# Expert weights loaded per slot into a ring of six, and butterfly steps moved to other slots and tiles

## What was changed

The eight w1 are no longer loaded together. SyncE loads for each slot the expert's w1 (128 x 512) from DRAM, and its row of both biases (132 columns) from a table in SBUF, into one of six places in `context`. TensorE, ScalarE and VectorE read the slot's place by a constant address, so the copy by VectorE and the register loads for w1 and the biases go. A slot's load waits until the slot six before it has left VectorE and the slot two before it has landed. Eight butterfly steps move into every second slot from 14 to 28; none is beside slots from 30 on and tiles 0 to 8 of the last attention; after each tile from 9 on come four and later five, and the remaining steps after the last tile.

```diff
+        weight_ring = context[:, 0:WEIGHT_RING * (HID + BW)].rearrange("p (n f) -> p n f", f=HID + BW)
...
@@ block.sync
-                sp.dma_start(moe_w1.rearrange("d (e f) -> d e f", e=NE), A["L2_ffn_w1"].rearrange("e d f -> d e f")
-                             ).then_inc(S("w_exp"), 16)
...
                 sp.wait_ge(S("t_s2"), 2 * 2 * NT)
+                sp.wait_ge(S("R_b1"), 1)
+                sp.wait_ge(S("w_moe"), 16 * 4)
                 for s_no in range(NS):
...
                     row = sp.value_load(row_int[0:1, s_no:s_no + 1], min_val=0, max_val=ROWS - P)
                     sp.dma_start(slot_x[:, s_no % RING, :], expert_rows[bass.ds(row, P), :]
                                  ).then_inc(S(f"q_out_slot_in{s_no % 2}"), 16)
+                    past(sp, "G_yo", s_no - WEIGHT_RING + 1)
+                    past(sp, f"w1_in{s_no % 2}", 32 * (s_no // 2))
+                    e = sp.value_load(expert_int[0:1, s_no:s_no + 1], min_val=0, max_val=NE - 1)
+                    sp.dma_start(slot_w1(s_no), A["L2_ffn_w1"][bass.ds(e, 1)].rearrange("e d f -> (e d) f")
+                                 ).then_inc(S(f"w1_in{s_no % 2}"), 16)
+                    sp.dma_start(weight_ring[:, s_no % WEIGHT_RING, HID:HID + BW],
+                                 moe_b[:, bass.ds(e, 1), :].rearrange("p e f -> p (e f)")
+                                 ).then_inc(S(f"w1_in{s_no % 2}"), 16)
...
@@ block.gpsimd
+            def butterfly_begins():
                 pool.wait_ge(S("w_f3"), 16 * 2)
                 pool.wait_ge(S("con_T"), 1)
-                pool.wait_ge(S("R_gate"), PARTS)
+                pool.wait_ge(S("R_slots"), PARTS)
+                for c in range(4):
+                    pool.wait_ge(S(f"scattered_{c}"), 16 * QT * PARTS)
                 butterfly_weights(0)
                 butterfly_weights(1)
...
-                    for _ in range(0 if v in (7, 12, 18) else 3 if k < 2 * STAGES else 4):
-                        if k < 12 * STAGES:
-                            butterfly_step(k)
-                            k += 1
+                    elif v > 8:
+                        butterfly_steps(4 if n_butterfly < 6 * STAGES else 5)
+                butterfly_steps(12 * STAGES)
...
+                    elif s_no == 12:
+                        butterfly_begins()
...
+                    elif 14 <= s_no < RETURN_FROM and s_no % 2 == 0:
+                        butterfly_steps(1)
...
@@ block.scalar
-                        e = act.value_load(expert_int[0:1, t:t + 1], min_val=0, max_val=NE - 1)
...
-                                               ACT.Gelu_apprx_tanh, bias=moe_b1[:, bass.ds(e * NC + c, 1)])
+                                               ACT.Gelu_apprx_tanh, bias=slot_b1(t, c))
...
@@ block.tensor
-                        pe.wait_ge(S("G_w1"), t + 2)
+                        pe.wait_ge(S(f"w1_in{(t + 1) % 2}"), 32 * ((t + 1) // 2 + 1))
                         for c in range(NC):
                             m = pe.matmul(bank[(t + 1) % 2][:, c * P:(c + 1) * P],
-                                          hid2[:, (t + 1) % 2, c * P:(c + 1) * P], slot_xT[:, (t + 1) % 2, :],
+                                          slot_w1(t + 1)[:, c * P:(c + 1) * P], slot_xT[:, (t + 1) % 2, :],
                                           start=True, stop=True)
...
@@ block.vector
-                        of_next = dve.value_load(expert_int[0:1, t + 2:t + 3], min_val=0, max_val=NE - 1)
-                        past(dve, "G_hp", t + 1)
-                        dve.tensor_copy(hid2[:, t % 2, :], moe_w1[:, bass.ds(of_next * HID, HID)]).then_inc(S("G_w1"), 1)
...
-                        e = dve.value_load(expert_int[0:1, t - 1:t], min_val=0, max_val=NE - 1)
...
                         dve.tensor_tensor(slot_y[:, (t - 1) % 4, :], bank[(4, 6)[(t - 1) % 2]][:, 0:P],
-                                          moe_b2_rows[:, bass.ds(e * P, P)], ALU.add).then_inc(S("G_yo"), 1)
+                                          slot_b2(t - 1), ALU.add).then_inc(S("G_yo"), 1)
```

More of the change, by code:

```diff
@@ L35 @@
 RING = 8
+BW = NC + P
+WEIGHT_RING = 6
 ROUTE_RING = 16
@@ L119, in gated_layers, with slot_w1, slot_b1, slot_b2 @@
         switch_b = sb("switch_b", [P, NE])
-        moe_w1 = context[:, :]
-        returned = (k_one[:, 0, :, :].rearrange("p i f -> p (i f)"), context[:, NT_PART * P:NT * P])
+        weight_ring = context[:, 0:WEIGHT_RING * (HID + BW)].rearrange("p (n f) -> p n f", f=HID + BW)
+        def slot_w1(slot):
+            return weight_ring[:, slot % WEIGHT_RING, 0:HID]
+        def slot_b1(slot, c):
+            return weight_ring[:, slot % WEIGHT_RING, HID + c:HID + c + 1]
+        def slot_b2(slot):
+            return weight_ring[:, slot % WEIGHT_RING, HID + NC:HID + BW]
+        returned = (k_one[:, 0, :, :].rearrange("p i f -> p (i f)"), context[:, 0:NT_PART * P])
         keep_home = [ap.rearrange("r (t b c) -> r t b c", b=HG, c=HR)
@@ L136, in gated_layers @@
         ident_blocks_bf = sb("ident_blocks_bf", [P, HR], BF16)
-        moe_b2_rows = sb("moe_b2_rows", [P, NE * P])
+        moe_b = sb("moe_b", [P, NE, BW])
         moe_w2 = sb("moe_w2", [P, NE, NC, P])
-        moe_b1 = sb("moe_b1", [P, NE * NC])
         moe_b1n = sb("moe_b1n", [NE * NC, P])
@@ L209, in gated_layers @@
         ring = late[:, 0:at].rearrange("p (n d) -> p n d", d=RW)
-        off_max, gate_exp = (late[:, at + i * NT * NE:at + (i + 1) * NT * NE].rearrange("p (t e) -> p t e", e=NE)
-                             for i in range(2))
-        at += 2 * NT * NE
+        off_max = sb("off_max", [P, NT, NE])
         logits = late[:, at:at + 2 * QT * NE].rearrange("p (b t e) -> p b t e", b=2, e=NE)
@@ L436, in later_weights @@
                 sp.dma_start(moe_b1n[:, :], A["L2_ffn_b1"].rearrange("e (c p) -> (e c) p", p=P)).then_inc(S("w_moe"), 16)
-                sp.dma_start(moe_b2_rows[:, :], A["L2_ffn_b2"].rearrange("e d -> (e d)").unsqueeze(0)
-                             .broadcast_to([P, NE * P])).then_inc(S("w_moe"), 16)
+                sp.dma_start(moe_b[:, :, NC:BW], A["L2_ffn_b2"].unsqueeze(0).broadcast_to([P, NE, P])
+                             ).then_inc(S("w_moe"), 16)
                 sp.dma_start(con_bias[:, 0, :], row("L3_ffn_b_con")).then_inc(S("w_con"), 16)
@@ L517, in returned_rows @@
                         sp.wait_ge(S(f"G_back{i}"), 16 * slots_before(part + 1, i))
-                    if part == PARTS - 1:
-                        sp.wait_ge(S("G_hp"), NS)
                     for n in range(NT_PART // GC):
@@ L693, in split_maxima, with butterfly_steps, beside_last_attention @@
                 pool.tensor_tensor(rows[:, :, 2, :], left, rows[:, :, 1, :], ALU.subtract).then_inc(S("t_na"), 1)
-            def beside_last_attention():
+            n_butterfly = 0
+            def butterfly_begins():
                 pool.wait_ge(S("w_f3"), 16 * 2)
                 pool.wait_ge(S("con_T"), 1)
-                pool.wait_ge(S("R_gate"), PARTS)
+                pool.wait_ge(S("R_slots"), PARTS)
+                for c in range(4):
+                    pool.wait_ge(S(f"scattered_{c}"), 16 * QT * PARTS)
                 butterfly_weights(0)
                 butterfly_weights(1)
-                k = 0
+            def butterfly_steps(n):
+                nonlocal n_butterfly
+                for _ in range(n):
+                    if n_butterfly < 12 * STAGES:
+                        butterfly_step(n_butterfly)
+                        n_butterfly += 1
+            def beside_last_attention():
                 for v in range(NT):
@@ L1047, in routing_weights @@
                     act.wait_ge(S("R_hot"), (part + 1) * NQ // PARTS)
-                    act.activation(gate_exp[:, at, :], off_max[:, at, :], ACT.Exp).then_inc(S("R_exp"), 1)
+                    act.activation(off_max[:, at, :], off_max[:, at, :], ACT.Exp).then_inc(S("R_exp"), 1)
                 routing_weights(0)
                 act.wait_ge(S("wT"), 2)
-                act.activation(moe_b1[:, :], bank[5][:, 0:NE * NC], ACT.Copy).then_inc(S("R_b1"), 1)
-                act.wait_ge(S("R_b1"), 1)
+                act.activation(moe_b[:, :, 0:NC], bank[5][:, 0:NE * NC].rearrange("p (e c) -> p e c", c=NC), ACT.Copy
+                               ).then_inc(S("R_b1"), 1)
                 act.wait_ge(S("t_pv"), 2 * 2 * NT)
-                act.wait_ge(S("R_slots"), 1)
                 for t in range(-2, NS):
@@ L1060, in _ @@
                         last_iteration(i)
-                    if t == NS_PART:
-                        act.wait_ge(S("R_slots"), 2)
                     if live(t + 2, NS):
@@ L1478, in last_weights @@
                     m.then_inc(S("wT"), 1)
-                pe.wait_ge(S("w_exp"), 32)
+                pe.wait_ge(S("w_exp"), 16)
                 pe.wait_ge(S("R_slots"), 1)
@@ L1953, in gates_of @@
                     dve.wait_ge(S("R_exp"), part + 1)
-                    link(dve.tensor_reduce(route_m[:, 0, at], gate_exp[:, at, :], AX.X, ALU.add))
```

(9 more changed lines are left out.)

## The program it belongs to

```python
def _L2_ffn_ref(x, switch_w, switch_b, w1, b1, w2, b2):     # E, F = 8, 512; width 128
    t = x.reshape(-1, d)
    route_prob = jax.nn.softmax(t @ switch_w + switch_b, axis=-1)
    route_prob_max = jnp.max(route_prob, axis=-1)
    routes = jnp.argmax(route_prob, axis=-1)
    out = jnp.zeros_like(t)
    for e in range(n_experts):
        h = jax.nn.gelu(t @ w1[e] + b1[e])
        y = h @ w2[e] + b2[e]
        out = jnp.where((routes == e)[:, None], y, out)
    return (out * route_prob_max[:, None]).reshape(b, s, d)

def butterfly(y, weights, dim):                  # nine stages, dim 512
    for stage in range(weights.shape[0]):
        s = 2 ** stage
        yr = y.reshape(*lead, dim // (2 * s), 2, s)
        a, b = yr[..., 0, :], yr[..., 1, :]
        w = weights[stage].reshape(dim // (2 * s), s, 2, 2)
        y = jnp.stack([w[..., 0, 0] * a + w[..., 0, 1] * b,
                       w[..., 1, 0] * a + w[..., 1, 1] * b], axis=-2).reshape(*lead, dim)
    return y

# _L3_ffn_ref
h = butterfly(x @ W_exp + b_exp, up_weights, 512)
h = butterfly(gelu(h + up_bias), down_weights, 512)
y = h @ W_con + b_con + down_bias
```

## The kernel as it stood

| | |
|---|---|
| time, median of 3 | 1123.49 us (1119.5 to 1127.83) |
| the profiled execution | 1125.47 us; its span 1123.7 us |
| TensorE busy | 924.2 us (82%) |
| VectorE busy | 764.3 us (68%) |
| ScalarE busy | 689.0 us (61%) |
| GpSimd busy | 465.0 us (41%) |
| slots | about 684 to 825 us of the span |
| last attention | about 825 to 1056 us; TensorE busy 51.0 us of 825 to 885, 91.2 us of 958 to 1056 |
| store of 256 KB to v_scratch, load of 256 KB into vals | 3.3 and 7.0 us from issue to landing |

### Its profile

How to read it: one execution, slowest core, us unless ns; L and a number is a source line. 1 busy time by engine, 2 the same in 40 slices (tenths; PEclk the granted TensorE clock), 3 DMA queues, 4 the chain that set the end, 5 groups by cost and what they waited for, 6 DMA issues and landing times.

```text
span 1123.7 us, 29679 instructions
## 1 busy us (share of the span) xinstructions
PE 924.2 (82%) x9560; PEld 571.5 (51%) x9560; DVE 764.3 (68%) x2051; ACT 689.0 (61%) x1494; POOL 465.0 (41%) x994
## 2 busy tenths in 40 slices
PE   3888889885659565799999985869788888999899
PEld 3644444443337333344555545758654444454698
DVE  3566777756968799778888864454547766667444
ACT  4555666646856566767777643545566567675466
POOL 5411112241134424301244434644768689777300
PEclk9999989995668768899999997999999899999999
DMA  6987656429999400000000001213131011111011
GB/s 187 160 83 82 45 43 49 38 29 244 182 181 181 111 1 1 1 1 2 2 16 16 12 11 36 61 46 91 42 90 59 20 39 40 58 54 44 6 36 35
DMA packets 287367, 68.43 MB, mean 61 GB/s; under 512 B 206433, under 2 KB 279969, under 8 KB 287234
## 3 DMA queue, kind: packets, MB, share of 16 engines
q1 hardware_dynamic: 281282, 51.86, 29.8%
q0 software_dynamic: 5088, 14.57, 3.8%
q10 hardware_dynamic: 864, 0.27, 0.1%
HBM read 35.20 MB, written 31.48 MB: 59 GB/s over the span
## 4 chain that ended last, share of the span: by engine, by line
PE 50%; DVE 25%; issue 9%; POOL 7%; ACT 3%; DVEq 2%; DMA 2%; SPq 2%; ACTq 0%; POOLq 0%
PE bank L1199 13%; DVE nmax L1651 7%; PE bank L1231 6%; PE bank L1313 3%; PE bank L1557 3%; PE bank L1549 2%; PE bank L1213 2%; POOL late L672 2%; DVE small L1830 2%; PE bank L1202 2%; DVE stats L1586 2%; PE bank L1322 2%; DVE q_one L1862 1%; DVE x L1994 1%; PE bank L1189 1%
## 5 line engine op out<-in xcount | busy, mean ns | idle before, releaser
L1651 DVE TENSOR_REDUCE nmax<-bank 128x8 f32<-128x1024 f32 x192 | 234.8, 1223 | 126.8 <-PE bank L1202 124.7
L880 ACT ACTIVATE probs_space<-bank 128x1024 f32<-128x1024 f32 x192 | 196.7, 1024 | 167.1 <-PE bank L1213 166.2
L1199 PE MATMUL bank<-q_one,k_all 32*128 32x512 f32 x768 | 222.3, 648 | 29.2 <-DVE nmax L1651 25.3
L1202 PE MATMUL bank<-k_one,q_all 32*128 32x512 f32 x768 | 221.7, 652 | 2.4 <-DVE nmax L1651 1.1
L1231 PEld LDWEIGHTS bank<-probs_space,vals 128*32 128x32 f32 x3072 | 73.9, 111 | 125.4 <-issue 124.8
L1231 PE MATMUL bank<-probs_space,vals 128*32 128x128 f32 x3072 | 127.1, 285 | 0.0
L1199 PEld LDWEIGHTS bank<-q_one,k_all 32*128 32x128 f32 x768 | 63.3, 189 | 58.8 <-issue 55.1
L687 POOL CAST nmax_parts<-nmax 128x16 bf16<-128x16 f32 x64 | 12.7, 199 | 179.7 <-DVE nmax L1651 140.3
L890 ACT ACTIVATE k_one<-k_all,one_head 128x512 f32<-128x512 f32 x96 | 68.9, 722 | 20.8 <-DVE k_all L1675 19.3
L1213 PE MATMUL bank<-nmax_one,ones_bf 12*128 12x512 bf16 x384 | 79.3, 386 | 0.0
L614 POOL TENSOR_TENSOR var_b<-stats 128x8 f32<-128x8 f32 (+3 forms) x33 | 7.6, 230 | 160.3 <-DVE stats L1586 158.6
(11 more groups left out here) (289 smaller groups left out, 2205.6 us busy)
## 6 DMA issues: line engine op xcount, KB each, us to landing
expert_rows<-zeros SPq DMA_DIRECT2D x8, 2193.0 KB, 32.1
late<-in_L_ffn_up_weights_dram POOLq DMA_DIRECT2D x9, 512.0 KB, 4.0
late<-_L_ffn_down_weights_dram POOLq DMA_DIRECT2D x9, 512.0 KB, 4.1
q_one<-expert_rows SPq DMA_DIRECT2D x46, 64.5 KB
q_scratch<-late SPq DMA_DIRECT2D x8, 256.0 KB
v_scratch<-moe_w SPq DMA_DIRECT2D x8, 256.0 KB, 3.3
vals<-v_scratch SPq DMA_DIRECT2D x8, 256.0 KB, 7.0
o_scratch<-o_tok SPq DMA_DIRECT2D x32, 64.0 KB, 3.1
```

Of the source, the lines that this page charges most:

```text
L880: act.activation(probs[:, 2 * g:2 * g + 2, :, :].rearrange("k g i q -> k (g i q)"), bank_pair[1][:, :, :].rearrange("k g f -> k (g f)"), A ...
L1199: pe.matmul(bank[2 + s], group(k_all, u, 2 * g + s), group(q_one, u, 2 * g + s), start=not masked, stop=False)
L1202: m = pe.matmul(bank[s], group(q_all, v, 2 * f + s), group(k_one, v, 2 * f + s), start=not masked, stop=True)
L1651: dve.tensor_reduce(nmax[:, u % 2, 0, :].rearrange("q (g i) -> q g i", i=HG)[:, 2 * g:2 * g + 2, :], bank_pair[0][:, :, :].rearrange("q g ...
```

## Forecast, written ahead of the run

VectorE was taken to pace the slots where it adds returned rows, with TensorE next; butterfly steps slowed the last attention's additions. 1123.5 - 9 - 13 + 4 gave about 1105 us, range 1093 to 1121.

## Timing with the edit

New time over old: 1.012, so slower.

| | before | changed |
|---|---|---|
| time, median of 10 | 1123.66 us | 1137.44 us |
| ratio to before | | 1.012 (95% interval 1.0094 to 1.0145) |
| the profiled execution | 1125.47 us | 1133.32 us |
| its span | 1123.7 us | 1131.6 us |

The changed kernel is slower by 1.2%. Its profiled execution is one of its shorter ones: the spans differ by 7.9 us, the medians by 13.8 us. The first stage lies ahead of the slots, and over the eight kernels traced here it ranges from 681.7 to 688.4 us without following any edit; the changed kernel's is the shortest of them.

What follows compares the result with a forecast made beforehand.

Steps and rivals of the forecast that it cites:

- 9 in the slots: Expert slots: net gain of 9 us, after part of a possible 16 us is lost to SyncE and waits.
- 13 in the first nine tiles of the attention: Last attention, first nine maxima splits: without butterfly steps, 7.5 us a tile falls to about 6.1, 13 us back.
- 4 in the later ones: Last attention from tile 9: displaced butterfly steps beside splits and seven left at the end give back 4 to 5 us.
- TensorE is then next, at roughly 2.5 us a slot.: Expert slots: with VectorE's copy and register loads gone, TensorE sets the pace at roughly 2.5 us a slot.
- The copy's price, 0.4 us over some 40 slots.: Expert slots starting every 2.99 us: removing the copy and register loads saves 0.4 us over some 40 slots, 16 us.
- The strongest way to the slower side: SyncE's in-order waits on landed weights hold each slot pair 7 us; 0.5 us more a slot, about 1137 us.
- two more issues and a register load per slot: Expert slots: SyncE's added work, one reason why not all of the 16 us arrives; no separate size.
- The wait at slot 12: Expert slots: GpSimd waits there for a transpose VectorE evacuates four slots later; one reason for less gain, no separate size.

## Looking back

### Why the prediction was wrong

The prediction was 1105 us, from 1123.5 - 9 in the slots - 13 in the first nine tiles of the attention + 4 in the later ones. The kernel took 1137.44 us, against 1123.66 us before. The attention went nearly as forecast. The slots were missed by 24 us: -9 forecast, +15.1 in the trace.

**The main cause of the slower kernel is SyncE's own work per slot, which the prediction left without a price: the slots' stage grew from 145.8 to 160.9 us, and with the lookup of the slot's expert alone left out of SyncE's program it took 147.5 us, 13.4 of the 15.1 us less.** The second cause is the butterfly steps of GpSimd beside the slots, with the wait ahead of them. With the ring of weights alone the stage took 155.2 us (+9.4) and the kernel 1.0% more; with the move of the steps alone the stage took 161.2 us (+15.4) and the kernel 0.9% more. The two do not add up: together they make 15.1 us, so beside the ring the steps and the wait cost 5.7 us. Nor does the lookup explain every place: around a bulk load of returned rows seven slots took 24.4 us in place of 15.2, and still 22.9 us with the lookup left out, which won its 13.4 us elsewhere. Why the steps cost less beside the ring is not shown; the ring takes away the copy that the steps stretched most, and a slot that is late for one reason may wait less for the other.

- *"TensorE is then next, at roughly 2.5 us a slot."* This is the step that failed for the ring. TensorE's own pace was even better, 1.9 us a slot where the rows were there in time, but SyncE came first, at 2.96 us from slot to slot: three starts of 0.33 to 0.50 us, and two registers fetched from the slot table one after the other. With the expert's lookup alone left out the distance fell to 2.1 us, and the kernel's ratio to the one before from 1.012 to 0.9984. The prediction counted "two more issues and a register load per slot" and gave them no price. The trace of the kernel before had one, in the row of SyncE's first five loads, each of which fetches a register:

```profile
684.38 5.41 SPq L539 DMA_DIRECT2D q_one<-expert_rows  x5
```

  Without the last start (0.34 us) that is 5.07 us for four distances, 1.27 us each. Two starts with a fetch and one without come to some 2.9 us (an estimate: 2 x 1.27, and 0.34 for the third), already above 2.5 us.

- *The copy's price, 0.4 us over some 40 slots.* The row that I read, one slot in 2.99 us, holds for slots 29 to 37, where VectorE also adds returned rows. The kernel before ran slots 22 to 28 in 2.1 to 2.5 us each, as two starts of VectorE's bias addition there show (start us, us, engine, line):

```profile
769.90 0.29 DVE L2025 TENSOR_TENSOR q_one<-bank,moe_b_rows 128x128 f32<-128x128 f32 x1 [0.67 <-PE bank L1515]
...
772.02 0.29 DVE L2025 TENSOR_TENSOR q_one<-bank,moe_b_rows 128x128 f32<-128x128 f32 x1 [0.66 <-issue]
```

  At 772.02 - 769.90 = 2.12 us a slot the copy was nearly hidden: it ended at 771.10 us, and TensorE began the products that read it at 771.45. A floor of 2.96 us costs 0.8 us in each of those slots, and leaves little to gain in the slots at 2.99 us (these nine took 23.8 us in place of 27.2). One stretch's pace was taken for the stage's.

- *The strongest way to the slower side* was given as 1137 us, by two loads in flight that take 7 us to land. The time is right by luck, and the mechanism is not. No such wait stands in SyncE's trace; with a quarter of the bytes of w1 the distance stayed at 2.96 us and the stage at 158.9 us (160.9 with all). What limits from slot to slot is the issuing and not the landing. The Trainium skill, Perfetto Trace Analysis, section DMA Instruction — HWDGE, says that the recorded span of such a start covers the sequencer's part and not the movement of the data; the trace agrees, with starts of 0.33 us for 256 KB.

- *The lost lead.* The prediction did not ask what SyncE's lead had hidden. Before, rows were fetched up to eight slots ahead. In the changed kernel TensorE waited 41.0 us in total for them (4.4 us before), and the bulk load of returned rows, which stood in front of a slot's rows in the same queue, opened a hole of 8.2 us between two slots. In that hole the DMA engines were full (share 1.00 for 4.1 us), and it stayed with the lookup left out (11.1 us). Slots 22 to 28, around it, took 24.4 us in place of 15.2 us: 9.2 of the stage's 15.1 us. That the bulk load is the cause is read from the trace and was not run.

- *The wait at slot 12* was seen in the diff and put with others into a loss of some microseconds. GpSimd stood there for 6.5 us in the changed kernel, and for 7.28 us with the steps moved alone. There, with the beginning moved to slot 17, behind the transpose that it waits for, and two steps fewer beside the slots, the stage was 6.3 us shorter; at 1.6 us a step, about 3 us of that are the wait's.

- *The eight steps beside the slots* had no price in the sum at all, and this is the step that failed for the move. With the move alone, leaving them and the wait out gave the whole 15.4 us back (145.4 us, ratio 0.9968); six of them without the wait cost 9.5 us, 1.6 us each. GpSimd had idle time enough. But one copy of 128 x 512 by VectorE went from 0.43 to 2.14 us beside a step of 1.76 us, and the mean of VectorE's small operation on a slot's row numbers, from 740 to 790 us, was 0.586 us with the eight steps and 0.153 us without. In the changed kernel, which has no such copy, three of the small operations take 2.3 to 2.4 us beside a step. The prediction used this very effect for the additions of returned rows (1.246 us beside steps, 0.345 us without) and did not carry it to the slots, where VectorE has work in every slot. The Trainium skill, SBUF — State Buffer, section SBUF: two separate sides, has a rule for it: VectorE's operations in a two-port mode or with two SBUF inputs share one pair of ports with GpSimd, and whichever starts second is blocked for the other's whole length. By that rule, the copy and the operation on row numbers (two SBUF inputs) would be stretched and the bias addition (one input in PSUM) not; the trace agrees, with 0.29 us for the latter beside steps and without. The order is not what the rule says: by the records the copy of 2.14 us began 0.09 us before its step, and still ended only behind it.

- *Tiles 0 to 9 of the attention: 13 us forecast, 10.7 us measured* (67.9 to 57.2), in each run with the new placing (57.0 to 57.2) and in none with the old (68.1). The mechanism was right. The row of 1.246 us that it was read from is the mean of ten of the sixteen additions; of all sixteen it was 0.972 us, and it fell to 0.521 us.

- *Later tiles: 4 to 5 us forecast, 7.0 us measured* (142.3 to 149.3). Right in kind and a little small; four steps and a split fill 6.9 to 7.5 us of GpSimd, where most tiles without steps come every 5.6 to 6.5 us. So the attention's net gain is 3.7 us, where 9 were counted.

The parts add up: -2.7 + 15.1 - 10.7 + 7.0 - 0.8 = +7.9 us, the difference of the two spans. The medians are 13.8 us apart, and which stage makes the other 6 us is open, since only one execution of each kernel has a trace; the stage ahead of the slots, 2.7 us shorter in this one, is a likely part. What the ring would be worth with neither SyncE's lookup nor steps beside the slots was not tried.

### What to carry to other kernels

Before a load is moved from "once" to "once per slot", price the issuing engine: count its starts and the register fetches between them, and compare the sum with the fastest stretch of the stage, not with the one where another engine happens to be slow. A queue that only just keeps up has no lead, and a bulk transfer or a late release in front of it can become a hole for all engines. Work for an idle GpSimd is not free where VectorE works in SBUF at the same time: beside slots that ran at 2.1 us and held a copy by VectorE, steps of 1.28 to 1.77 us cost 1.6 us each; beside slots without the copy, eight steps and a wait cost 5.7 us together. So look for a stretch where VectorE itself waits. And two edits that each cost something should be run each alone: here their costs did not add.

### What the runs showed of the hardware

- A start on SyncE that needs a register fetched from SBUF came 1.17 us after the start before it in the changed kernel, and the same start with a constant address 0.40 us with the expert's lookup left out. One such fetch per slot, with the making of the address, made 0.85 us of the distance between slots (2.96 against 2.1 us).
- In the changed kernel SyncE sets the pace and the list of waits hardly names it (4.6 us once between two slots' loads): its queue shows starts of 1.2 us in 2.96 us with gaps that no row explains, and the wait stands with TensorE instead (41.0 us).
- In the slots' stage the granted clock was 0.95 before and 0.88 in the changed kernel, where TensorE had more holes; its busy time for the same matmuls rose from 116.15 to 121.47 us. Eight matmuls with w1 took 1.91 us at a granted clock of 0.50, the lower of its two levels (788.6 to 790.8 us, right behind an idle time of 4.56 us), and 1.06 us at 1.00, the higher one (777.9 to 779.1 us).
